# Two DRAM sums instead of three, four gathers to five adding transfers, and filler products on PE in the expert layers

## The chip, the core and the metric

One core of a Trainium2 chip runs the whole program. Its engines are PE (matrix products), DVE and ACT (elementwise work and reductions), POOL (which here mostly issues indirect transfers) and SP (which issues plain transfers). 16 DMA engines move the data of both. The metric is the device time of one execution in microseconds (us); lower is better.

## The reference, cut to what is computed

The input x is 2048 tokens of 256 values. The same expert layer stands before and after causal attention, with half its output added:

```
x = x + 0.5 * moe(layernorm(x))
x = x + attention(layernorm(x))       # 4 groups, 4 heads each, head size 128, RoPE
x = x + 0.5 * moe(layernorm(x))

moe: logits = x @ w_cls.T             # 32 experts and 32 "zero" experts
     scores = softmax(logits); the 8 highest of scores + bias are chosen
     w      = chosen scores, normalized, times 1.5
     each real expert takes its first 128 tokens: y = (silu(x Wg) * (x Wu)) Wd
     out    = sum of w * y over a token's chosen real experts, times (1 + sum of w of its zero experts)
```

## The kernel before

The program is written engine by engine with semaphores. `ffn` is called twice (layers 1 and 2), `attention` between them. x stays in SBUF as 16 tiles of 128 tokens.

**Opening of `ffn`.** SP writes zeros into a spare row block and, by `zero(a)` (L289), into three sums in DRAM (`acc_dram`, 2176 KB each). Then come the weights of the first four experts (`fetch(0)`, L284 and L286), the normalized rows (L301) and the scores (L305) into `row_dram`, and `fetch(1)`. Meanwhile PE transposes x in eight steps of two tiles (L456); ACT copies each out (`evict(q)`, L376); PE forms the logits (L444); ACT exponentiates a quarter of the tiles at a time (`exponent(q)`, L384); DVE finds the top 8 and writes masks, quarter by quarter. PE turns masks into ranks (L476 to L481). `keep_warm(n)` (L436) issues n products of an identity with ones, 512 columns wide, that nobody reads. From ranks DVE and PE find the token of each slot of each expert, eight experts a group (`pick`, L495; `place`, L503), and DVE writes `tok_index` (L729). The first gather waits for the rows and scores in DRAM and for the first group's `tok_index`.

**Loop over 32 experts.** For each expert POOL gathers 128 rows (`gather`, L334) into one of 12 places; PE transposes them (`turn`), DVE copies (L749), PE forms gate and up (L523), ACT and DVE form the activation, PE the down product (L534), ACT weighs it (`weigh`). The results of experts 0, 1, 2 and 4 stay in SBUF and are added through PE products (`sum_tile`). Those of the other 28 go by an adding indirect transfer (`scatter(n)`, L343) into DRAM sum `SUM_OF[n] = n % SUMS`. Each adding transfer waits for the landing of the one before it in the same sum, because two at once could lose an addition. POOL runs strictly in order: ten gathers (`AHEAD`), then for every expert e gather e+10 and the adding transfer of e. From expert 12 on a gather waits until its place is free. SP fetches weights of four experts at a time, 1.5 MB, each time PE is at a certain expert.

**Closing.** When all adding transfers of a sum have landed, SP loads it in four parts (L316); DVE adds each of its 16 tiles, scaled by `factor`, into x (L810). After sum 2 in layer 2 the parts of x are stored. Attention begins after a barrier.

Of the kernel before, what the change touches and what calls it, by code (L numbers as in the profile page):

```python
# [21 lines left out]
E, Z, K, CAP = 32, 32, 8, 128  # L22
# [6 lines left out]
NG = E // EG  # L29
HALF = NT // 2  # L30
QUARTER = NT // 4
ROWS_IN, ROWS_OUT, AHEAD = 12, 8, 10
FETCH = 4
RESIDENT = 20
COMBINED = (0, 1, 2, 4)
SCATTERED = [e for e in range(E) if e not in COMBINED]
SUMS = 3
SUM_OF = [n % SUMS for n in range(len(SCATTERED))]
PAIR = 2 * P
SUM_AT = [10 + m for m in range(NT)]  # L40
ON_POOL = NT // 2
# [134 lines left out]
def ffn(nc, n, c, sem, x, x_loaded, w, out):  # L176
# [11 lines left out]
    with top:  # L188
# [78 lines left out]
        def landed(n):  # L267
            return 16 * SUM_OF[:n + 1].count(SUM_OF[n])

# [6 lines left out]
        def _(sp):  # L276
# [11 lines left out]
            def zero(a):  # L288
                sp.dma_start(acc_dram[a].rearrange("(p t) m -> p t m", p=P),  # L289
                             c["zeros"][:, 0:M].unsqueeze(1).to_broadcast([P, ROWS_DRAM // P, M])).then_inc(acc_zeroed, 16)  # L290

            for a in range(SUMS):
                zero(a)
            fetch(0)
            for q in range(4):
                ts = slice(q * NT // 4, (q + 1) * NT // 4)
# [5 lines left out]
            for h in range(2):  # L302
                hs = slice(h * HALF, (h + 1) * HALF)
                sp.wait_ge(exp_done, (h + 1) * HALF)
                sp.dma_start(token_rows[:, hs, M:ROW], score[:, hs, 0:E]).then_inc(score_stored, 16)  # L305
            fetch(1)
            for i in range(2, E // FETCH):
                sp.wait_ge(gu_banked, (i - 2) * FETCH + 1)
# [16 lines left out]
        def _(pool):  # L325
# [29 lines left out]
            pool.wait_ge(spare_zeroed, 16)  # L355
            pool.wait_ge(xn_stored, 64)
            pool.wait_ge(score_stored, 32)
            for e in range(AHEAD):
                gather(e)
            pool.wait_ge(acc_zeroed, 16 * SUMS)  # L360
            for e in range(E):
                if e + AHEAD < E:
                    gather(e + AHEAD)
                if e in SCATTERED:
                    scatter(SCATTERED.index(e))

        @block.scalar
        def _(act):
# [26 lines left out]
            nc.scalar.activation(small[:, 1, :], small[:, 0, :], ACT.Sqrt).then_inc(root_done, 1)  # L395
            act.wait_ge(table_primed, 1)
            nc.scalar.activation(primed[:, :], c["spare"][:, :], ACT.Exp, scale=0.0).then_inc(table_primed, 1)
            exponent(0)
            evict(5)
            exponent(1)  # L400
            evict(6)
            evict(7)
            for q in range(2, 4):
                for t in range(ON_POOL + (q - 2) * QUARTER, ON_POOL + (q - 1) * QUARTER):
# [27 lines left out]
        def _(pe):  # L432
# [16 lines left out]
            for q in range(NT // 2):  # L449
                if first:  # L450
                    pe.wait_ge(x_loaded[q // 2], 16)
                if q >= 2:
                    pe.wait_ge(xt_copied, q - 1)
                for t in range(2):
                    for ch in range(MC):
                        ins = pe.transpose(xt_bank[q % 2][:, (t * MC + ch) * P:(t * MC + ch + 1) * P],  # L456
                                           x[:, 2 * q + t, ch * P:(ch + 1) * P], c["ident"][:, :])
                ins.then_inc(xt_banked, 1)
                if first and q == 0:
                    pe.wait_ge(cls_centred, 1)  # L460
                    for ch in range(MC):
                        ins = pe.transpose(lg[:, ch, :], wcls[:, ch * P:(ch + 1) * P], c["ident"][0:EZ, 0:EZ])
                    ins.then_inc(cls_banked, 1)
                if first and q == 1:
                    pe.wait_ge(cls_copied, 1)
                if q >= 1:
                    logits(q - 1)
            logits(NT // 2 - 1)

            if first:  # L470
                pe.wait_ge(c["late_made"], LATE_STEPS)
            for q in range(4):
                ts = slice(q * QUARTER, (q + 1) * QUARTER)
                keep_warm(8)
                pe.wait_ge(mask_ready, q + 1)
                pe.matmul(rank[:, ts, :], c["before"][:, :], mask16[:, ts, 0:E], start=q == 0, stop=False,  # L476
                          skip_group_check=True)
# [73 lines left out]
            keep_warm(10)  # L551
            pick(0)
            place(0)
            pick(1)
            place(1)
            turn(0)
            for e in range(E + 1):
                if e < E:
# [974 lines left out]
```

## Time and profile before

| | |
|---|---|
| median of three runs | 1664.1 us (1663.65 to 1666.55) |
| the profiled execution | 1666.37 us, of which 1664.6 us are the span |
| layer 1 | 0 to 169.1 us |
| attention | 169.4 to 1500 us |
| layer 2 | 1500.1 to 1664.6 us |
| busy over the span | PE 92%, DVE 76%, ACT 60%, POOL 24% |
| zero transfers (`ffn_acc_dram<-zeros`) | 6 of 2176 KB |
| adding transfers, gathers | 56, 64 |

Times in the profile are microseconds from the start of the span. An engine's row has its start, how long it was busy, the source line, the operation and what it writes and reads; in brackets the idle time before it and what ended it. PE's granted clock is a share of full speed: 1.00 is 2.4 GHz and 0.50 is 1.2 GHz. The time from a transfer's issue to its landing ends with the update of its semaphore. The busy shares are means over stages with different limits, so each stage is to be read by itself.

### The profile page before, as it was taken

The numbers are of one execution on the slowest core, as the hardware profiler recorded it, in microseconds if no ns is written. First come the engines' busy times: TensorE is split into PE (matmuls) and PEld (weight loads), VectorE is DVE, ScalarE is ACT, GpSimd is POOL, SyncE is SP. The second block draws the span as 40 slices with busy tenths as digits, with TensorE's granted clock in tenths as the row PEclk, the third lists the DMA queues.
The fourth block names the chain that finished last, engine by engine and source line by source line (L and its number), as shares of the span: only waits on it lengthen the run. The fifth ranks groups of instructions, "written<-read, shape, count | busy, mean of one in ns | idle before, by whom it ended". The sixth has DMA issues, their size and how long they took to land. (4 is left out here: it accounts for less than half of the span.)

```text
span 1664.6 us, 29128 instructions
## 1 busy us (share of the span) xinstructions
PE 1524.7 (92%) x9228; PEld 1286.5 (77%) x9228; DVE 1260.2 (76%) x2872; ACT 998.1 (60%) x2513; POOL 404.4 (24%) x339
## 2 busy tenths in 40 slices
PE   7792899999998999999989999999999999997890
PEld 6691588888886888888878888888788888885690
DVE  7554887878876878788778788887888887867654
ACT  4121767676766676766666667677767666754230
POOL 4773602020204020202140202011302011103782
PEclk9796999999999999999999999999999999998895
DMA  9887200000000000000000000000000000009788
GB/s 313 233 200 186 67 8 1 6 0 6 5 9 3 8 1 6 0 6 7 7 3 8 1 6 0 6 7 8 1 8 4 3 3 0 1 1 292 212 199 227
DMA packets 85252, 85.79 MB, mean 52 GB/s; under 512 B 8288, under 2 KB 82080, under 8 KB 85152
## 3 DMA queue, kind: packets, MB, share of 16 engines
q1 hardware_dynamic: 74016, 67.77, 13.0%
q0 software_dynamic: 11136, 16.78, 5.4%
q8 instruction: 51, 0.84, 0.2%
q14 instruction: 49, 0.40, 0.1%
HBM read 56.72 MB, written 27.82 MB: 51 GB/s over the span
## 5 line engine op out<-in xcount | busy, mean ns | idle before, releaser
L1313 PE MATMUL at_o<-at_pt,at_vv 128*128 128x512 f32 (+3 forms) x1920 | 496.9, 380 | 5.9 <-DVE at_pt L1461 5.4
L1286 PE MATMUL at_s<-at_kt,at_qt 128*128 128x512 f32 (+3 forms) x1920 | 482.1, 377 | 12.6 <-ACT at_prob L1188 10.3
L1195 ACT ACTIVATE at_pt<-at_t 128x512 fp32r<-128x512 f32 (+3 forms) x640 | 339.0, 537 | 240.5 <-PE at_t L1302 237.7
L1461 DVE TENSOR_TENSOR at_pt<-at_t,at_pt 128x512 fp32r<-128x512 f32 (+3 forms) x640 | 381.9, 606 | 110.5 <-ACT at_pt L1195 108.0
L1188 ACT ACTIVATE at_prob<-at_s,at_neg_max 128x512 f32<-128x512 f32 (+3 forms) x640 | 396.9, 627 | 113.9 <-DVE at_neg_max L1443 96.2
L1438 DVE TENSOR_REDUCE at_row_max<-at_s 128x1 f32<-128x512 f32 (+2 forms) x576 | 345.6, 618 | 82.1 <-PE at_s L1286 76.9
L1286 PEld LDWEIGHTS at_s<-at_kt,at_qt 128*128 128x128 f32 x1920 | 323.2, 191 | 55.1 <-ACT at_prob L1188 15.1
L1313 PEld LDWEIGHTS at_o<-at_pt,at_vv 128*128 128x128 f32 x1920 | 315.7, 190 | 53.0 <-DVE at_pt L1461 12.8
L1131 POOL TENSOR_TENSOR at_swapped<-at_swapped,at_sin 128x512 f32<-128x512 f32 x80 | 106.9, 1336 | 952.9 <-ACT at_swapped L1165 952.5
L1302 PE MATMUL at_t<-ident,at_prob 128*128 128x128 f32 x2176 | 331.0, 274 | 5.0 <-issue 3.6
L1302 PEld LDWEIGHTS at_t<-ident,at_prob 128*128 128x128 f32 x2176 | 262.8, 141 | 58.0 <-issue 6.7
L1188 ACT ACTIVATION_READ_ACCUMULATOR at_prob<-at_s,at_neg_max 128x1 f32 x640 | 133.4, 208 | 0.0
L1134 POOL TENSOR_TENSOR at_turned<-at_turned,at_swapped 128x512 f32<-128x512 f32 x80 | 111.0, 1388 | 77.1 <-DVE at_turned L1417 73.8
L1475 DVE SCALAR_TENSOR_TENSOR x<-at_t,at_inv_sum,x 128x256 f32<-128x256 f32 x256 | 110.4, 478 | 10.9 <-PE at_t L1327 10.6
L1327 PE MATMUL at_t<-at_wo,at_ot 128*128 128x256 f32 x768 | 111.4, 290 | 1.4 <-DVE at_ot L1465 1.4
L1327 PEld LDWEIGHTS at_t<-at_wo,at_ot 128*128 128x128 f32 x768 | 98.5, 191 | 3.5 <-DVE at_ot L1465 2.3
L1241 PE MATMUL at_s<-at_xt,at_wq 128*128 128x512 f32 x372 | 98.5, 400 | 0.0
L412 ACT ACTIVATE ffn_gate<-ffn_gu 128x128 f32<-128x128 f32 x64 | 17.7, 277 | 134.4 <-PE ffn_gu L523 134.4
L343 POOL DMA_INDIRECT ffn_acc_dram<-ffn_ys,ffn_tok_index x56 | 91.0, 1625 | 23.2 <-issue 11.9
L1165 ACT ACTIVATE at_swapped<-at_s 64x512 f32<-64x512 f32 x152 | 90.1, 593 | 8.5 <-PE at_s L1241 4.0
L523 PE MATMUL ffn_gu<-ffn_rows_t,ffn_wgu 128*128 128x128 f32 x512 | 76.6, 297 | 4.6 <-DVE ffn_rows_t L749 2.9
L749 DVE COPY ffn_rows_t<-ffn_xt 128x256 f32<-128x256 f32 x64 | 27.1, 424 | 70.0 <-PE ffn_xt L511 70.0
(210 smaller groups left out, 1463.8 us busy)
## 6 DMA issues: line engine op xcount, KB each, us to landing
ffn_wgu<-in_L_ffn_w_gate_up_dram SPq DMA_DIRECT2D x16, 1024.0 KB, 6.5
ffn_acc_dram<-zeros SPq DMA_DIRECT2D x6, 2176.0 KB, 16.2
ffn_acc<-ffn_acc_dram SPq DMA_DIRECT2D x24, 512.0 KB, 8.7
ffn_wd<-in_L_ffn_w_down_dram SPq DMA_DIRECT2D x16, 512.0 KB, 8.3
ffn_row_dram<-ffn_xn SPq DMA_DIRECT2D x8, 512.0 KB, 8.9
x<-in_L_attn_x_dram SPq DMA_DIRECT2D x4, 512.0 KB, 5.8
at_wq_raw<-in_L_attn_w_aq_dram SPq DMA_DIRECT2D x16, 128.0 KB, 2.1
at_wo_raw<-in_L_attn_w_ao_dram SPq DMA_DIRECT2D x16, 128.0 KB, 2.0
```

The source lines that it names most:

```text
L1131: pool.tensor_tensor(swapped[:, r, :], swapped[:, r, :], sin[:, cs], ALU.mult).then_inc(x_sin, 1)
L1134: pool.tensor_tensor(turned[:, r, :], turned[:, r, :], swapped[:, r, :], ALU.add).then_inc(x_turned, 1)
L1188: nc.scalar.activation(prob[(a // NB) % 2][:, a % NB, k0:k1], score_bank(a, ch)[:, 0:k1 - k0], ACT.Exp, bias=neg_max[:, a % STATS:a % STAT ...
L1195: nc.scalar.activation(pt[:, item_no(i, j) % SLOTS, 0, c0:], t_bank[bank_of(kind, (what, which))][:, c0:], ACT.Copy).then_inc(t_hi, 1)
L1241: ins = pe.matmul(x_bank(kind, which)[:, :], ws[:, wi, mc, :], xt[:, xi, mc, ch * BW:(ch + 1) * BW], start=m == 0 and mc == 0, stop=m == 2 ...
L1286: ins = pe.matmul(out, qt[:, qi, a * P:(a + 1) * P], kt[:, ki, k0:k1], start=m == 0, stop=m == 2 and ch < i)
L1302: ins = pe.transpose(bank[:, r * P:(r + 1) * P], prob[i % 2][:, r, j * P:(j + 1) * P], c["ident"][:, :])
L1313: ins = pe.matmul(o_bank[:, c0:], vv[:, vi, j, :], pt[:, slot, pi, c0:], start=m == 0 and j == 0, stop=m == 2 and j == NB * (i + 1) - 1)
L1327: ins = pe.matmul(bank[:, t * M:(t + 1) * M], ot[:, oi, tt * P:(tt + 1) * P], wo[:, wi, :], start=m == 0, stop=m == 2)
L1438: ins = dve.tensor_reduce(out, score_bank(a, ch)[:, 0:width], AX, ALU.max, negate=n == 1)
L1461: dve.tensor_tensor(pt[:, slot, 1, c0:], t_bank[bank_of(kind, (what, which))][:, c0:], pt[:, slot, 0, c0:].bitcast(F32), ALU.subtract).the ...
L1475: ins = dve.scalar_tensor_tensor(x[:, tt + t, :], bank[:, t * M:(t + 1) * M], inv_sum[:, tt + t:tt + t + 1], x[:, tt + t, :], ALU.mult, AL ...
```

## The change

- `SUMS` is 2. One zero transfer, four loads and 16 additions of DVE go in each layer. The adding transfers alternate between two sums.
- `GATHERED_AT` sets POOL's order: 14 gathers ahead of the first adding transfer (they were 14 too, since the four gathers e+10 of experts 0 to 3 came ahead of it), and then four gathers to every five adding transfers, in place of one to one. The wait for the zeros stands behind all 14.
- On ACT `evict(5)` and `evict(6)` each move ahead of the exponentials that they followed.
- On PE `keep_warm(4)` comes after each logit step from q = 4 on (four times), `keep_warm(8)` after `place(0)`, `keep_warm(4)` after `place(1)`, and the four `keep_warm(8)` among the ranks become `keep_warm(6)`.

```diff
-ROWS_IN, ROWS_OUT, AHEAD = 12, 8, 10
+ROWS_IN, ROWS_OUT = 12, 8
-SUMS = 3
+SUMS = 2
 SUM_OF = [n % SUMS for n in range(len(SCATTERED))]
+GATHERED_AT = [min(E, ROWS_IN + 2 + (4 * n + 2) // 5) for n in range(len(SCATTERED))]
...
-            for a in range(SUMS):
-                zero(a)
+            zero(0)
+            zero(1)
             fetch(0)
...
+            for a in range(2, SUMS):
+                zero(a)
             fetch(1)
...
-            for e in range(AHEAD):
+            for e in range(GATHERED_AT[0]):
                 gather(e)
             pool.wait_ge(acc_zeroed, 16 * SUMS)
-            for e in range(E):
-                if e + AHEAD < E:
-                    gather(e + AHEAD)
-                if e in SCATTERED:
-                    scatter(SCATTERED.index(e))
+            for n in range(len(SCATTERED)):
+                if n and GATHERED_AT[n] > GATHERED_AT[n - 1]:
+                    gather(GATHERED_AT[n] - 1)
+                scatter(n)
...
+            evict(5)
             exponent(0)
-            evict(5)
+            evict(6)
             exponent(1)
-            evict(6)
             evict(7)
...
                 if q >= 1:
                     logits(q - 1)
+                if q >= 4:
+                    keep_warm(4)
             logits(NT // 2 - 1)
...
-                keep_warm(8)
+                keep_warm(6)
                 pe.wait_ge(mask_ready, q + 1)
...
             pick(0)
             place(0)
+            keep_warm(8)
             pick(1)
             place(1)
+            keep_warm(4)
             turn(0)
```

On POOL, from the first gathers of layer 1 on (`ffn_rows` is a gather, `ffn_acc_dram` an adding transfer), before:

```order
L334 DMA ffn_rows<-ffn_row_dram,ffn_tok_index 128x288 x14
L343 DMA ffn_acc_dram<-ffn_ys,ffn_tok_index 2176x256
L334 DMA ffn_rows<-ffn_row_dram,ffn_tok_index 128x288 x2
L343 DMA ffn_acc_dram<-ffn_ys,ffn_tok_index 2176x256
L334 DMA ffn_rows<-ffn_row_dram,ffn_tok_index 128x288
L343 DMA ffn_acc_dram<-ffn_ys,ffn_tok_index 2176x256
L334 DMA ffn_rows<-ffn_row_dram,ffn_tok_index 128x288
L343 DMA ffn_acc_dram<-ffn_ys,ffn_tok_index 2176x256
```

and now:

```order
L337 DMA ffn_rows<-ffn_row_dram,ffn_tok_index 128x288 x14
L346 DMA ffn_acc_dram<-ffn_ys,ffn_tok_index 2176x256
L337 DMA ffn_rows<-ffn_row_dram,ffn_tok_index 128x288
L346 DMA ffn_acc_dram<-ffn_ys,ffn_tok_index 2176x256
L337 DMA ffn_rows<-ffn_row_dram,ffn_tok_index 128x288
L346 DMA ffn_acc_dram<-ffn_ys,ffn_tok_index 2176x256 x2
L337 DMA ffn_rows<-ffn_row_dram,ffn_tok_index 128x288
L346 DMA ffn_acc_dram<-ffn_ys,ffn_tok_index 2176x256
```

Gather 15 moved behind the second adding transfer, and at every fifth place two adding transfers now stand together.

On PE, in layer 1's logits (`ffn_xt` are the transposes, `ffn_lg`, `ffn_slot` and `ffn_gu<-wcls_t` the logits, `ffn_gu<-ones,ident` the filler products), before:

```order
L456 MATMUL ffn_xt<-ident,x 128x128 x4
L444 MATMUL ffn_lg<-wcls_t,ffn_xn_t 128x64 x4
L456 MATMUL ffn_xt<-ident,x 128x128 x4
L444 MATMUL ffn_slot<-wcls_t,ffn_xn_t 128x64 x4
L456 MATMUL ffn_xt<-ident,x 128x128 x4
L444 MATMUL ffn_slot<-wcls_t,ffn_xn_t 128x64 x4
```

and now:

```order
L458 MATMUL ffn_xt<-ident,x 128x128 x4
L446 MATMUL ffn_lg<-wcls_t,ffn_xn_t 128x64 x4
L438 MATMUL ffn_gu<-ones,ident 128x512 x4
L458 MATMUL ffn_xt<-ident,x 128x128 x4
L446 MATMUL ffn_slot<-wcls_t,ffn_xn_t 128x64 x4
L438 MATMUL ffn_gu<-ones,ident 128x512 x4
L458 MATMUL ffn_xt<-ident,x 128x128 x4
```

Four wide products came between a logit step and the next transposes, for which ACT's next copy waits.

On ACT, after the table for the exponentials is loaded (L397), before:

```order
L397 ACTIVATE ffn_primed<-spare 128x1
L384 ACTIVATE ffn_score,ffn_small<-ffn_lg,ffn_small 128x64 x4
L376 ACTIVATE ffn_xn_t<-ffn_xt 128x2x2x128
L384 ACTIVATE ffn_score,ffn_small<-ffn_lg,ffn_small 128x64 x4
L376 ACTIVATE ffn_xn_t<-ffn_xt 128x2x2x128 x2
```

and now:

```order
L399 ACTIVATE ffn_primed<-spare 128x1
L378 ACTIVATE ffn_xn_t<-ffn_xt 128x2x2x128
L386 ACTIVATE ffn_score,ffn_small<-ffn_lg,ffn_small 128x64 x4
L378 ACTIVATE ffn_xn_t<-ffn_xt 128x2x2x128
L386 ACTIVATE ffn_score,ffn_small<-ffn_lg,ffn_small 128x64 x4
```

The copies of transposes 5 and 6 moved ahead of the first and second quarter's exponentials.

## Rows read from the trace of the kernel before

**Rows 1.** Busy time by stretch: stretch, us, then PE, PEld, DVE, ACT, POOL, clock, DMA, GB/s

```profile
169.40:1500.10 1330.70, 1301.20 (x7744) 1095.48 (x7744) 1063.49 (x2209) 911.94 (x2276) 219.46 (x166) 0.99 0.02 6
1537.20:1637.70 100.50, 78.38 (x563) 69.93 (x563) 49.55 (x147) 24.05 (x64) 78.58 (x60) 0.89 0.80 189
```

**Rows 2.** Timeline of SP, then chain that ended last (start, us, what), opening of layer 2

```profile
1500.55 11.09 SPq L289 DMA_DIRECT2D ffn_acc_dram<-zeros  x3
...
1504.07 7.56 SPq L289
...
1529.22 7.02 DMA ffn_row_dram<-ffn_score
```

**Rows 3.** Timelines of PE, DVE and POOL (start, us, what, idle before), opening of layer 2

```profile
1516.59 3.62 PE L436 MATMUL ffn_gu<-ones,ident 128*128 128x512 bf16 x8
...
1528.20 0.29 DVE L680 TENSOR_SCALAR ffn_pos<-ffn_slot 128x128 int16<-128x128 f32 x1 [4.17 <-PE ffn_slot L481]
...
1534.69 0.16 DVE L729 SCALAR_TENSOR_TENSOR ffn_tok_index<-ffn_slot,ffn_filler 128x8 uint32<-128x8 f32 x1
...
1537.17 1.10 POOL L334 DMA_INDIRECT ffn_rows<-ffn_row_dram,ffn_tok_index  x1 [18.82 <-DMA ffn_row_dram<-ffn_score]
```

**Rows 4.** Timelines of PE, ACT, DVE and POOL, opening of layer 1

```profile
16.09 1.06 PE L456 MATMUL ffn_xt<-ident,x 128*128 128x128 f32 x4
...
14.73 0.60 ACT L376 ACTIVATE ffn_xn_t<-ffn_xt 128x512 f32<-128x512 f32 x1 [1.86 <-PE ffn_xt L456]
...
17.00 0.40 ACT L384 ACTIVATE ffn_score<-ffn_lg,ffn_small 128x64 f32<-128x64 f32 x1
...
38.76 0.16 DVE L729 SCALAR_TENSOR_TENSOR ffn_tok_index<-ffn_slot,ffn_filler 128x8 uint32<-128x8 f32 x1
...
43.60 1.21 POOL L334 DMA_INDIRECT ffn_rows<-ffn_row_dram,ffn_tok_index  x1 [17.00 <-issue]
```

**Rows 5.** A stretch ahead of layer 2's first experts (columns of rows 1); PE's timeline there

```profile
1537.00:1540.00 3.00, 2.19 (x16) 1.92 (x16) 0.61 (x3) 0.00 (x0) 2.22 (x3) 0.50 1.07 346
...
1542.92 2.05 PE L523 MATMUL ffn_gu<-ffn_rows_t,ffn_wgu 128*128 128x128 f32 x8 [0.61 <-DVE ffn_rows_t L749]
...
1557.39 1.16 PE L523 MATMUL ffn_gu<-ffn_rows_t,ffn_wgu 128*128 128x128 f32 x8 [0.15 <-DVE ffn_rows_t L749]
```

**Rows 6.** Timeline of POOL in both loops

```profile
64.38 2.55 POOL L343 DMA_INDIRECT ffn_acc_dram<-ffn_ys,ffn_tok_index  x1 [2.60 <-ACT ffn_ys L423]
...
88.02 1.58 POOL L343 DMA_INDIRECT ffn_acc_dram<-ffn_ys,ffn_tok_index  x1 [2.12 <-ACT ffn_ys L423]
...
1557.96 2.54 POOL L343 DMA_INDIRECT ffn_acc_dram<-ffn_ys,ffn_tok_index  x1 [1.94 <-ACT ffn_ys L423]
...
1579.93 1.59 POOL L343 DMA_INDIRECT ffn_acc_dram<-ffn_ys,ffn_tok_index  x1 [0.30 <-issue]
...
1585.01 0.99 POOL L334 DMA_INDIRECT ffn_rows<-ffn_row_dram,ffn_tok_index  x1 [0.30 <-issue]
...
1589.61 1.59 POOL L343 DMA_INDIRECT ffn_acc_dram<-ffn_ys,ffn_tok_index  x1 [0.36 <-issue]
...
1630.18 1.55 POOL L343 DMA_INDIRECT ffn_acc_dram<-ffn_ys,ffn_tok_index  x1 [0.30 <-issue]
```

**Rows 7.** SP's fetches; landings of L343 in 1579.5:1581 and 1589.2:1591; POOL's waits for landings

```profile
1579.14 0.37 SPq L284 DMA_DIRECT2D ffn_wgu<-in_L_ffn_w_gate_up_dram  x1
...
1589.11 0.37 SPq L284 DMA_DIRECT2D ffn_wgu<-in_L_ffn_w_gate_up_dram  x1
...
DMA to landing us min/median/max: 8.9/8.9/8.9
...
DMA to landing us min/median/max: 7.7/7.7/7.7
...
POOL ffn_acc_dram L343 <- DMA ffn_acc_dram<-ffn_ys,ffn_tok_index: 0.9, 3, 0.3
```

**Rows 8.** Chain that ended last, at the last landing (start, us, what); DVE's timeline

```profile
1633.89 3.81 DMA ffn_acc_dram<-ffn_ys,ffn_tok_index
...
1641.71 19.34 DVE L810 SCALAR_TENSOR_TENSOR x<-ffn_acc,ffn_factor,x 128x256 f32<-128x256 f32 x48 [17.58 <-DMA ffn_acc<-ffn_acc_dram]
```

## Prediction, written before the changed kernel was timed

> **What bounds the kernel now.** I read the stretches first [rows 1]. Attention, from 169.4 to 1500.1 us, is 1331 us with a PE clock of 0.99, and the change touches nothing in it. All that can move lies in the two expert layers, 169 and 164 us long. Each has three parts: an opening up to the first gather (43.6 and 37.1 us), a loop over 32 experts up to the landing of the last adding transfer (101.8 and 100.5 us), and a closing sum (24.0 and 26.9 us). In layer 2's loop POOL is busy 78.6 of 100.5 us [rows 1], and 0.30 us of overhead stands before each of its 60 transfers [rows 6]; that makes 97. So in the loop it is POOL's queue that ends last, not PE.
>
> In the opening the reader is to look for what the first gather waits for. In layer 2 SP issues three zero transfers in 11.09 us, then weights, rows and scores; the last score transfer lands at 1536.24, and the gather follows at 1537.17 [rows 2, 3]. But the second condition of that gather, the token index, is written at 1534.85, only 1.4 us before [rows 3]. In layer 1 the two are further apart: index at 38.92, gather at 43.60 [rows 4]. In the closing DVE adds 48 tiles without a pause, 19.34 us, from 4.0 us after the last landing [rows 8].
>
> **The closing sum.** 16 of 48 additions go: 16 x 19.34/48 = 6.45 us per layer. They are on the path, since DVE is the only one at work and the loads keep ahead of it. Second, which transfer is last in which sum: with three sums the last one (number 27) is in sum 0, so all loads wait for it. With two sums, sum 0 ends with number 26 and its load starts one transfer earlier, 1.55 + 0.30 = 1.86 us [rows 6]. What is late next is the second sum's load; it is issued as transfer 27 lands, 6.45 us of additions lie between, and DVE starts 4.0 us after the landing that lets a load go [rows 8]: covered. Together -8.3 us per layer, **-16.6**.
>
> **The opening, layer 2.** One zero transfer less is 2.2 MB of some 10.5 MB in a stretch where the DMA engines are 0.97 to 1.0 busy: SP's issuing of the third one took 7.56 of the 11.09 us [rows 2]. Then the index chain decides. DVE waits 4.17 us for PE's rank products, because PE's 8 filler products took 3.62 us at half clock: PE had idled for `evict(5)`, which stood behind `exponent(0)` [rows 3]. Now `evict(5)` stands ahead, PE gets four products after each of four logit steps, and the fillers shrink from 8 to 6. PE is then ready when the last mask is (1524.03). I take 3.7 of the 4.17 us, since `exponent(0)` starts one copy later and a part of that may reach DVE. Index at 1531.1, gather at 1532.0 to 1533 if the scores have landed, as the missing 7.56 us allow: -4.6 us. PE's first experts run at half clock (2.05 us for eight products against 1.16 later) [rows 5]. With 8 and 4 fillers in the holes after `place` the clock should stay up: some 0.9 to 1.0 us less in each of three experts. This takes away the 1.94 us for which the first adding transfer waited [rows 6]. First adding transfer: -4.6 - 1.8 = **-6.4**.
>
> **The opening, layer 1.** Here DVE's chain from the first exponential to the last mask has no gap, and PE runs cold: the sixth group of transposes starts at 16.09, `exponent(0)` at 17.00 [rows 4]. Four products of 512 columns at half clock (3.62/8 x 4 = 1.8 us) now stand ahead of those transposes, and `evict(5)` ahead of `exponent(0)`: transposes at 17.9 to 18.9, then the copy (0.60), so exponentials start at 19.4 instead of 17.0. The index slips by 2.4 to 2.7 us to 41.6, the gather comes at 42.5 instead of 43.60. The zero transfer buys 4.7 us, the products eat all but 1.1. With the higher clock the 2.60 us wait of the first adding transfer goes too [rows 6]: -1.1 - 2.7 = **-3.8**.
>
> **The order of gathers.** The same 32 gathers and 28 adding transfers are issued, 1.28 and 1.89 us apiece with overhead [rows 6]. The 14 first gathers are the same too. After that four gathers go with five adding transfers, where it was one with one. Moved work costs nothing on POOL as long as it never idles. In layer 1 it does: adding transfer 6 waits for PE's expert 10 until 88.02 [rows 6], before as after, and now two more gathers (2 x 1.28) are still to come behind it: **+2.1** after what is hidden. PE gets its rows later, the last gather has six adding transfers behind it (11 us), and gather to weighted result takes 9: still covered.
>
> **The new wait.** An adding transfer waits for the landing of the one before it in its sum: two back now, three back before. All that is queued behind it on POOL waits along, gathers included; PE has 5 to 20 us of rows ahead and isn't held. Three back is 3 x 3.17 = 9.5 us, and no wait of POOL on such a landing was longer than the ordinary 0.3 us [rows 7]. Two back is 6.35 us, or 5.07 where no gather lies between (two places in five). A landing in quiet takes 3.8 us [rows 8], but behind a weight fetch far more: the one issued at 1589.61, 0.5 us after the fetch of 1589.11, takes 7.7 us (8.2 after the fetch's issue); the one of 1579.93, 0.8 us after its fetch, takes 8.9 (9.7) [rows 6, 7]. I take 8.9 us after the fetch, between both. The first adding transfer comes anywhere from 0 to 3.2 us after the fetch. The wait two later is then 8.9 + 0.3 less that, less the spacing: on average 1.3 us with two gathers between, 2.5 us with one, weighted 1.8 us. Five fetches fall into each loop; in layer 1 two of the waits hide under that for expert 10. Among the last six adding transfers every second one waits 3.81 + 0.3 - 2 x 1.86 = 0.4 us: 0.8. Layer 1: 3 x 1.8 + 0.8 = **+6.2**; layer 2: 5 x 1.8 + 0.8 = **+9.8**. Ends: only the 0.8 per layer, or 4.1 us (a spacing of 5.07 met at once by each fetch) for each fetch.
>
> The row says that a transfer of POOL's queue behind a fetch of SP's queue comes out about with the fetch's end. The Trainium skill (DMA: Bandwidth & Descriptors, "SWDGE vs HWDGE vs iDMA") says that each DMA engine goes round-robin between the queues of software and hardware descriptors. By that rule the small transfer would pass in turns with the big one and be through in about twice its quiet time, and the waits would be near nil, which is the first rival; the measured 7.7 and 8.9 us don't agree with it, so the sum goes by the rows.
>
> **Sum.** -16.6 - 6.4 - 3.8 + 2.1 + 6.2 + 9.8 = -8.7 us. The profiled execution took 1666.4 us, 2.3 above the median of the three runs shown: 1657.7 there, **1655.4** as a median.
>
> **The rivals.**
> Waits near nil: with fewer POOL transfers under way each lands sooner, and the scatter pattern may fall between the fetches. Eight waits of 1.8 us go: -14.4, so **1641**. For it: the quiet landing of 3.8 us leaves 1.3 us of room. Against: both rows behind fetches.
> Slower by the landings: an adding transfer that waited for a fetch is issued just ahead of the next one, since PE asks for a fetch each 10 us (1579.14, 1589.11), and the pattern locks with only two adding transfers per fetch. Eight waits of 4.1 instead of 1.8 us: +18.4, so **1674**. It decides from an average wait of some 3 us per fetch on.
> The opening brings nothing: layer 1's exponentials start late, the clock falls again in the holes, and the scores in layer 2 land no sooner as SP must wait for the normalized rows. Then 9.2 of the 10.2 us of the openings are missing: **1664.6**. For it: DVE's unbroken chain in layer 1. Against: PE's idle stretches in layer 2 are just where the products go.
> The change doing less than it says isn't likely: with two sums the third loop of zeros is empty, and POOL's order is written out.
>
> **How the numbers follow.** The forecast 0.50 (own range 1648 to 1663), waits near nil 0.15, slower 0.15, nothing from the opening 0.20. The range reaches to the first rival and most of the way to the slow one: 1641 to 1671. A measurement here tells 0.2%, 3.3 us. Faster than 1660.8: 0.85 of the forecast, the first rival, 0.1 of the last, 0.60. Slower than 1667.4: the slow rival and a third of the last, 0.22. Between: 0.18.
>
> **What would show it.** DVE's additions of the closing 32 in 12.9 us, starting some 2.1 us after the last landing. First gather near 42.5, and 5 us after layer 2 starts less than now. A clock of 1.0 from 1535 to 1548 (moved). POOL idle before adding transfers "until DMA" some 15 us in both layers, in pieces of 1 to 4 us right behind fetches: under 3 us gives the first rival, over 25 us the slow one. It would be wrong if attention's 1331 us moved, or if PE's loop were starved by late gathers.

## The result, and the profile after

| | before | after |
|---|---|---|
| median, us | 1664.2 (1661.81 to 1668.65, 20 runs) | 1670.5 (1662.35 to 1674.46, 20 runs) |
| a second set on another occasion (the last experiment) | 1665.0 | 1669.1 (1667.7 to 1671.34, 7 runs) |
| after / before | | 1.0033, interval 1.0024 to 1.0042 |

The forecast was 1655.4; the kernel became slower by 6.3 us, and lies at the upper end of the range. Its runs spread over 12 us, those of before over 7. The first profiled execution of the changed kernel took 1664.12 us, 6.4 below its median, and doesn't show what a usual run does. It was profiled a second time; that execution took 1669.86 us, near the median, and it stands for "after" below. Against the profiled execution of before (1666.37 us):

| part, us | before | after | change | forecast |
|---|---|---|---|---|
| layer 1: start to first adding transfer | 64.4 | 63.2 | -1.2 | -3.8 |
| layer 1: from there to the last landing | 81.0 | 93.9 | +12.9 | +8.3 |
| layer 1: closing | 23.7 | 16.2 | -7.5 | -8.3 |
| attention | 1330.8 | 1323.0 | -7.8 | 0 |
| layer 2: start to first adding transfer | 58.1 | 56.8 | -1.3 | -6.4 |
| layer 2: from there to the last landing | 79.7 | 95.6 | +15.9 | +9.8 |
| layer 2: closing | 23.3 | 16.0 | -7.3 | -8.3 |
| sum, with -0.2 of rest | | | +3.5 | -8.7 |

Layer 2 is counted from attention's last addition, 1499.9 us before and 1496.3 after.

Three things differ from the forecast: the loops lose 10.7 us more, the openings give 7.7 less, and attention, which the change doesn't touch, gives 7.8. The closings give 1.8 less.

**Stretches.** Three stretches of after (us, PE, PEld, DVE, ACT, POOL busy, clock, DMA share, GB/s): attention, layer 2 from the first gather to the last landing, and a piece of its opening. They answer to [rows 1, 5].

```profile
173.40:1496.30 1322.90, 1297.45 (x7744) 1092.03 (x7744) 1062.53 (x2209) 911.55 (x2276) 219.42 (x166) 1.00 0.02 6
1529.50:1648.70 119.20, 89.36 (x572) 76.54 (x570) 50.33 (x149) 24.05 (x64) 77.61 (x60) 0.86 0.64 152
1533.00:1535.00 2.00, 1.03 (x7) 0.48 (x6) 1.02 (x5) 0.00 (x0) 1.39 (x3) 0.50 0.37 115
```

The stretch from first gather to last landing is 119 us in place of 100.5, with as much of POOL's work in it (77.6 us against 78.6). PE's clock stands at 0.50 shortly ahead of the first experts, as before.

**The loop.** POOL's timeline in layer 2 (start, us, what, idle before), then SP's fetches there, then the landing of the transfer of 1576.19. They answer to [rows 6, 7].

```profile
1569.64 1.68 POOL L346 DMA_INDIRECT ffn_acc_dram<-ffn_ys,ffn_tok_index  x1 [3.62 <-DMA ffn_acc_dram<-ffn_ys,ffn_tok_index]
...
1576.19 1.60 POOL L346 DMA_INDIRECT ffn_acc_dram<-ffn_ys,ffn_tok_index  x1 [0.30 <-issue]
...
1579.42 1.56 POOL L346 DMA_INDIRECT ffn_acc_dram<-ffn_ys,ffn_tok_index  x1 [0.30 <-issue]
1586.17 1.59 POOL L346 DMA_INDIRECT ffn_acc_dram<-ffn_ys,ffn_tok_index  x1 [5.19 <-DMA ffn_acc_dram<-ffn_ys,ffn_tok_index]
...
1595.24 1.56 POOL L346 DMA_INDIRECT ffn_acc_dram<-ffn_ys,ffn_tok_index  x1 [2.97 <-DMA ffn_acc_dram<-ffn_ys,ffn_tok_index]
```

```profile
1576.20 0.37 SPq L285 DMA_DIRECT2D ffn_wgu<-in_L_ffn_w_gate_up_dram  x1
...
1586.18 0.37 SPq L285 DMA_DIRECT2D ffn_wgu<-in_L_ffn_w_gate_up_dram  x1
```

```profile
DMA to landing us min/median/max: 9.3/9.3/9.3
```

The adding transfer of 1576.19 leaves as SP fetches (1576.20) and lands 9.3 us later, at 1585.44. Transfer 8, two later, waits for it 5.19 us and starts at 1586.17. At 1586.18 SP fetches again, so transfer 8 lands late too, and transfer 10 waits 2.97 us. Over the whole program the waits of POOL for such landings are (us in total, times, longest):

```profile
POOL ffn_acc_dram L346 <- DMA ffn_acc_dram<-ffn_ys,ffn_tok_index: 35.1, 14, 5.2
```

Two of the 14, of 1.2 us each, are transfer 2 of each layer. The profile puts them down to a landing, but that had come 1.6 and 2.1 us earlier, and the result of its expert only 0.28 us earlier: they are waits for results. The other twelve make 32.8 us, less the ordinary 0.3 each 29.2 us, where [rows 7] had none. In layer 2 four of them, of 3.3, 4.9, 2.7 and 3.0 us, come from transfers issued beside fetches.

**The closing.** The chain that ended last, at layer 2's end (start, us, what), and DVE's additions; they answer to [rows 8].

```profile
1638.46 3.75 DMA ffn_acc_dram<-ffn_ys,ffn_tok_index
...
1642.25 0.69 issue
1642.94 3.72 DMA ffn_acc_dram<-ffn_ys,ffn_tok_index
```

```profile
1651.53 1.67 DVE L816 SCALAR_TENSOR_TENSOR x<-ffn_acc,ffn_factor,x 128x256 f32<-128x256 f32 x4 [13.25 <-DMA ffn_acc<-ffn_acc_dram]
1653.38 11.30 DVE L816 SCALAR_TENSOR_TENSOR x<-ffn_acc,ffn_factor,x 128x256 f32<-128x256 f32 x28 [0.18 <-DMA ffn_acc<-ffn_acc_dram]
```

32 additions take 1.67 and 11.30 us, 13.0 in all, and start 2.9 us after the last landing (1648.67). The chain also shows the end of the loop: transfer 24 landed at 1642.21, and 0.73 us passed before transfer 26 started. The same 0.73 stands between landing and start at 1585.44 and 1586.17, and in all twelve waits.

**The openings.** SP's zero transfers, POOL's first gather, and DVE's and PE's rows in layer 2; they answer to [rows 2, 3, 5].

```profile
1496.94 3.55 SPq L290 DMA_DIRECT2D ffn_acc_dram<-zeros  x2
```

```profile
1529.51 1.22 POOL L337 DMA_INDIRECT ffn_rows<-ffn_row_dram,ffn_tok_index  x1 [12.93 <-DVE ffn_tok_index L735]
```

```profile
1521.97 0.29 DVE L686 TENSOR_SCALAR ffn_pos<-ffn_slot 128x128 int16<-128x128 f32 x1 [0.47 <-PE ffn_slot L485]
```

```profile
1527.91 0.19 PE L507 MATMUL ffn_slot<-own,ffn_spread 128*128 128x8 f16 x1 [0.97 <-DVE ffn_spread L724]
1527.96 3.57 PE L438 MATMUL ffn_gu<-ones,ident 128*128 128x512 bf16 x8
1531.32 2.16 PE L499 MATMUL ffn_slot<-ffn_vals,ffn_hot_hi 128*128 128x64 f16 x16
...
1540.39 2.08 PE L527 MATMUL ffn_gu<-ffn_rows_t,ffn_wgu 128*128 128x128 f32 x8 [0.52 <-DVE ffn_rows_t L755]
```

DVE's wait for the ranks fell from 4.17 to 0.47 us, and the gather comes 33.2 us after the layer's start in place of 37.3. But from 1524 on PE has holes like the 0.97 us ahead of `place(0)`, the clock falls at 1526.8, and the eight fillers behind `place(0)` take 3.57 us at half clock. They stand ahead of `pick(1)` and of the first transposes, and the first expert's gate and up products still take 2.08 us each time.

### The profile page after: what moved, and what is told of

The parts are those of the page before. It is cut to its first block and busy times, and to the rows that moved or that the text cites. A ratio compares the mean times of both kernels' runs of the same rounds, so it can differ in the third digit from the quotient of the medians.

```text
span 1662.3 us, 29168 instructions
## 1 busy us (share of the span) xinstructions
PE 1535.7 (92%) x9268; PEld 1289.4 (78%) x9268; DVE 1244.3 (75%) x2840; ACT 999.3 (60%) x2513; POOL 404.6 (24%) x339
## 6 DMA issues: line engine op xcount, KB each, us to landing
ffn_acc_dram<-zeros SPq DMA_DIRECT2D x4, 2176.0 KB, 13.7
```

## The experiments

Every kernel was timed beside the kernel before on the same chip. "Idle" is POOL's idle time from the first adding transfer on, beyond 0.3 us each. Loops, idle and closing come from one profile of each kernel; the two profiles of the changed kernel (experiment 15) differ by 2.1 and 2.7 us in their loops, so a difference of that size between single profiles isn't clear.

**1. Three sums again.** The changed kernel with `SUMS = 3`; **2. two sums alone**, the kernel before with `SUMS = 2`; **3. the changed kernel with the old opening.**

```diff
-SUMS = 2                      # 1, from after
+SUMS = 3
-SUMS = 3                      # 2, from before
+SUMS = 2
-            evict(5)           # 3, from after: order of ACT and fillers as before
             exponent(0)
+            evict(5)
...
```

> The changed kernel with three sums again; its gather order, fillers and copies stay. Theory (the two-sum waits are the loss): POOL's loop from the first adding transfer to the last landing falls from 91.8 and 92.9 us back to 79 to 83 us, because the wait is for a landing three back. The closing grows by 7.5 us a layer again. Net about -24 + 15 = -9 us against the changed kernel, near 1662 us. Rival (the order, four gathers to five adding transfers, is the loss): the loops stay at 89 us or more, and the time rises to some 1680 us.

> The kernel before with two sums and nothing else. Theory: loops of 92 us or more, since one-to-one order leaves 11 adding transfers alone at the end, where every second one waits 0.85 us, and the landings behind fetches cost as much as in the changed kernel; +13 a layer, -7.5 a layer in the closing: 1664 + 11 = 1675 us. Rival (order is the loss): loops near 82 us, 1654 us.

> The changed kernel with the opening of the kernel before on PE and ACT: no fillers after the logits, eight among the ranks, none after place, copies behind the exponentials. Theory: in layer 2 the index comes 3.5 us later again and the first adding transfer with it, layer 1 is nearly the same: +2 to +4 us against the changed kernel, 1673. Rival (the fillers run at half clock on the path and cost what they give): no change, 1670 or below.

| | median | ratio | loops | idle | closing |
|---|---|---|---|---|---|
| 1 | 1663.7 | 0.9991 [0.9982, 1.0000] | 81.9, 80.4 | 2.9, 1.7 | 23.8, 23.5 |
| 2 | 1669.2 | 1.0026 [1.0017, 1.0035] | 90.5, 92.8 | 11.8, 11.5 | 16.5, 13.2 |
| 3 | 1674.7 | 1.0065 [1.0052, 1.0079] | 93.5, 95.3 | 14.5, 16.3 | 15.9, 16.3 |

Two sums alone make the loops 9.5 and 13.1 us longer; with three sums again they are nearly as they were. So the loss comes with waiting two back in place of three, and it is larger than the gain in the closing. The 1675 us expected for 2 was too much: 1669.2. 3 against 2 gives the order of gathers: with two sums the medians are 5.6 us apart, the loops 3.0 and 2.5 us, and POOL's idle time 2.7 and 4.8 us, so in these profiles the order costs its time as longer waits of POOL; with three (1) the loops are 0.9 and 0.7 us longer than before. Three differs from the changed kernel by the opening only and is 4.2 us slower than it, by which the opening seemed worth something. Its first adding transfers start at 61.7 and 56.8 us, though, against 63.2 and 56.8: no later. So the 4.2 us don't come from there; 8 to 13 show where they are.

**4. Nothing fetched in the loop**, and **6. half fetches.** 4 fetches weights for 12 experts only, and the other 20 use those again, which leaves part of the computation out. 6 fetches two experts at a time, as far ahead as before.

```diff
-            for i in range(2, E // FETCH):                    # 4
-                sp.wait_ge(gu_banked, (i - 2) * FETCH + 1)
-                fetch(i)
+            sp.wait_ge(gu_banked, 1)
+            fetch(2)
...
-FETCH = 4                                                     # 6
+FETCH = 2
...
-            for i in range(2, E // FETCH):
-                sp.wait_ge(gu_banked, (i - 2) * FETCH + 1)
+            for i in range(4, E // FETCH):
+                sp.wait_ge(gu_banked, (i - 4) * FETCH + 1)
```

> The changed kernel with the weights of the first 12 experts only: the fetches of experts 12 to 31 are left out, and those experts compute with the weights of experts 0 to 11. Theory (landings are late because they come out with a fetch): no adding transfer takes over 5 us to land after the third fetch, POOL's waits for landings fall to the pairs without a gather between, under 4 us a loop, and the loops to 82 to 84 us. Rival (landings are late by POOL's own traffic): landings of 6 to 9 us remain and the loops stay near 92 us.

> The changed kernel with weights fetched two experts at a time (0.75 MB), twice as often, with the same lead. Theory (an adding transfer behind a fetch comes out with the fetch): landings behind a fetch fall from 7 to 9 us to about 5 to 6, so two back (6.4 us) is no wait any more; POOL idles 3 to 6 us in a loop where it idled 13 to 14, loops of 82 to 85 us, 1654 to 1658. Rival (the bytes per time decide, not the size of the piece): twice as many shorter waits, loops near 90 us, no change.

4: 1647.4 us, 0.9895 [0.9877, 0.9913], two runs; loops 82.8 and 82.7, idle 4.0 and 4.1, none of it a wait for a landing but in the tail. 6: 1657.6 us, 0.9949 [0.9936, 0.9963]; loops 86.3 and 89.4, idle 7.2 and 9.2. Landings of the adding transfers in layer 2 of 4 (1575 to 1600 us), and of two of 6 beside a fetch:

```profile
DMA to landing us min/median/max: 3.8/3.8/3.9
```

```profile
DMA to landing us min/median/max: 4.7/4.9/5.1
```

Without fetches every landing in this stretch takes 3.8 us (3.6 to 3.9 in both loops, the first of each aside). Of the transfers issued from 0.9 us ahead of a fetch to 1.5 us behind it, those of 6 take 4.1 to 6.3 us to land, and those of the changed kernel, beside a whole fetch, 6.6 to 9.3 in its two profiles. The wait is the fetch's.

**11. Half fetches in the kernel before**, the control of 6 (the edit of 6, with eight semaphores for the fetches, used twice over).

> The kernel before with weights fetched two experts at a time and nothing else. Theory (half fetches helped the changed kernel, 1657.6 against 1670.5, only because landings behind them come sooner; the kernel before waits three back and never for a landing): 1663 to 1665, ratio within 0.2% of 1. Rival (smaller fetches help by themselves, through weights or rows that come sooner): 1655 to 1660.

1664.9 us against 1664.8, 0.9998 [0.9988, 1.0008], idle 0.6 and 0.2, landings beside a half fetch 4.8 to 7.2 us. Smaller fetches bring nothing by themselves; they help only where a transfer waits two back.

**5. Longer fillers**, to hold the clock in the holes: 14 behind `place(0)`, 4 behind `pick(1)`, 4 behind `place(1)`.

```diff
-            keep_warm(8)
+            keep_warm(14)
             pick(1)
+            keep_warm(4)
             place(1)
```

> The changed kernel with 14 fillers after the first place (was 8), 4 more between the second pick and its place, 4 behind it. In the changed kernel the clock fell at 42.0 and 1523.4, in holes of 1.3 and 0.97 us that the fillers left. Theory: with the holes filled the clock stays at 1.00 through the first experts, expert 0's rows are copied no later, experts 1 to 3 come 1 us sooner each, and the first adding transfer at 60 us in layer 1 (was 62.7) and 2 to 3 us sooner in layer 2. The loops are unchanged, so 4 to 6 us less than the changed kernel's 1670.5. Rival (clock falls anyhow, the fillers run at half clock): 3 to 5 us more per layer on the path, 1676.

1667.7 us (1662.03 to 1675.03), 1.0006 [0.9994, 1.0018]. Its profiled execution lies 7 us above its median, so only the opening is read in it: the clock fell at 36.5 all the same, the first expert's rows were copied at 47.8 (46.9 in the changed kernel), and the first adding transfer started at 62.7 (63.2). So up to the first adding transfer what the fillers delay they give back in clock, and no more. The whole kernel is faster than the changed one all the same: its ratio to before is 1.0006 where that one's is 1.0033 [1.0024, 1.0042] and, a second time, 1.0028, by these ratios some 4 us. Its one profile, at the slow end of its runs, doesn't show where; this stays open.

**7. Sum 0 ends early.** The kernel before, three sums, but from transfer 22 on only sums 1 and 2 alternate. Sum 0 is loaded and added while the last six transfers run. The third zero transfer goes behind the third fetch, and POOL waits for it only ahead of its first transfer into sum 2.

```diff
-SUM_OF = [n % SUMS for n in range(len(SCATTERED))]
+SUM_OF = [n % SUMS if n < 22 else 1 + n % 2 for n in range(len(SCATTERED))]
-            for a in range(SUMS):
-                zero(a)
+            zero(0)
+            zero(1)
...
                 fetch(i)
+                if i == 2:
+                    zero(2)
...
```

> The kernel before with three sums used otherwise: adding transfers 0 to 21 rotate over three sums, so that each waits for one three back while the fetches run; 22 to 27 alternate between sums 1 and 2, so sum 0 is complete six transfers before the end, and its load and 16 additions lie beside the rest of the loop. The zeros of sum 2 are written after the third fetch. Theory: gathers start as with two sums (39.8), loops 81 plus some 2.5 us for pairs at the end, closing 16 us: about -3 + 2.5 - 7.5 = -8 us a layer, 1648 us. Rival (DVE or the load of sum 0 disturbs the loop, or the late zeros do): closing above 20 us or loop above 86, 1660 or more.

**9. The same with half fetches.**

> The kernel with three sums of which the first takes no transfer after number 21 (1657.4 us), now with weights fetched two experts at a time. Theory (a landing takes as long as what is left of the fetch ahead of it): the transfers that wait two back near the end are released sooner, and the loops of 86.6 and 87.6 us lose 1 to 2 us each: 1654 to 1656. Rival (what holds them is the 2 MB load of the first sum, not a fetch): loops as before, 1657 to 1658, and the one wait of 4 to 5 us near the end of each loop stays.

7: 1657.4 us, 0.9946 [0.9933, 0.9960]; loops 86.6 and 87.6, closing 14.7 and 13.6. 9: 1657.9 us, 0.9956 [0.9942, 0.9970]; loops 86.1 and 85.2, closing 14.3 and 16.3. POOL's last rows in layer 2 of 7, and SP's loads of the sums:

```profile
1622.22 1.55 POOL L347 DMA_INDIRECT ffn_acc_dram<-ffn_ys,ffn_tok_index  x1 [1.09 <-DMA ffn_acc_dram<-ffn_ys,ffn_tok_index]
1628.79 1.55 POOL L347 DMA_INDIRECT ffn_acc_dram<-ffn_ys,ffn_tok_index  x1 [5.01 <-DMA ffn_acc_dram<-ffn_ys,ffn_tok_index]
...
1633.24 1.55 POOL L347 DMA_INDIRECT ffn_acc_dram<-ffn_ys,ffn_tok_index  x1 [1.01 <-DMA ffn_acc_dram<-ffn_ys,ffn_tok_index]
```

```profile
1619.66 21.19 SPq L318 DMA_DIRECT2D ffn_acc<-ffn_acc_dram  x11
```

Sum 0's 2 MB load is issued at 1619.66, and the transfers issued at 1619.58 and 1622.22 land 8.5 and 7.2 us later, as late as beside a fetch: one wait of 5.01 us. The rival of experiment 9 holds: half fetches move nothing, and a long wait near the end stays (4.5 and 3.6 us); the load delays it. The early end still wins, since it takes the 16 additions out of the closing and the wait two back comes only after the fetches. It wins less than the 16 us expected: against the profile of before, loop and closing together are 3.4 and 1.9 us shorter, and another 3.0 us of 7's gain come from the openings (first adding transfer 63.2 and 56.3 us after the layer's start, before 64.4 and 58.1), where the third zero transfer is out of the way.

**8. The new opening alone**, on the kernel before: its ACT order and fillers.

> The kernel before with only the new opening: copies ahead of the exponentials, four fillers after four logit steps, six among the ranks, 8 and 4 after place. Theory: with three zero transfers SP's queue, not the index, lets the first gather go, so it comes at 43 and 37 us as before; the fillers behind place run at half clock and delay expert 0 by 0 to 1 us. 0 to +2 us, 1664 to 1666. Rival (the opening is what gains): -3 us or more, 1661.

1660.3 us, 0.9960 [0.9946, 0.9973]. First adding transfer at 65.2 and 58.8 us, no sooner than before (64.4, 58.1); loops 80.8 and 81.2. Up to the last addition the layers are 0.5 and 2.2 us longer than before, attention is 6.3 us shorter. The median is 5.6 us below that of before in the same set (1665.8), and attention alone accounts for that. **10** puts that opening on 9.

> As e9, with the new fillers and the new order on ACT. Theory A (the opening's own gain of 3.9 us, 1660.3 against 1664.2, adds to the other): e9 less 3.9, some 1651. Theory B (in the profile of that kernel both layers were no shorter, 169.5 and 163.4 us against 169.1 and 161.2 up to the last addition, and only attention was, so the gain comes and goes with attention's clock drops): within 1.5 us of e9 in the layers, and the median differs only by where attention's clock falls, between -4 and +1.

1653.1 us, 0.9934 [0.9917, 0.9950], 4.8 us below 9, while attention differs by 5.5 (1324.4 against 1329.9) and the layers by 0.6 the other way.

**12 and 13. The opening untouched, PE's program longer.** In all eight profiles with the new opening (15 counted in) attention took 1322.5 to 1324.7 us, in all six without it 1329.7 to 1330.8. These two put 20, or 8, narrow products at the end of each layer's PE program in the kernel before, where PE has nothing to do.

```diff
                 if e in SUM_AT:
                     sum_tile(SUM_AT.index(e))
+            for _ in range(20):                               # 8 in the other
+                ins = pe.matmul(gu_bank[0][:, 0:P], c["ident16"][:, :], c["ones16"][:, :], start=True, stop=True)
+            ins.then_inc(kept_warm, 1)
```

> The kernel before with 20 narrow products (128 columns) at the end of each layer's PE program, where PE has nothing else to do; the opening, the sums and the loop are untouched, and 20 is the number by which the changed kernel's PE program is longer ahead of attention. Theory (the place of attention's instructions in PE's program decides whether a second idle stretch follows the one at two group edges): the stretches of 1.1 to 2.1 us 'issue' ahead of the first products of L1302's line are gone, attention takes 1324.5 us in the profile, the median is 4 to 6 us below the kernel before, 1658 to 1660. Rival (something in the new opening itself, such as the clock it hands over, does it): attention 1330 us, median 1664.

> As e12 with 8 products in place of 20. If the place of the instructions decides, attention is again at one of the two levels (1324.5 or 1330 us), and which one tells how far they have to move; if any shift at all did it, 1324.5; if neither, 1330 and a median of 1664.

20: 1659.1 us, 0.9956 [0.9939, 0.9972]. 8: 1660.1 us, 0.9969 [0.9957, 0.9982]. The opening is what it was (first gather 43.4 and 43.9, 38.4 and 37.1). PE's timeline at the first of two edges between groups of attention, before and with 20:

```profile
536.59 0.95 PE L1286 MATMUL at_s<-at_kt,at_qt 128*128 128x512 f32 x3 [2.65 <-ACT at_prob L1188]
539.64 1.11 PE L1302 MATMUL at_t<-ident,at_prob 128*128 128x128 f32 x4 [2.10 <-issue]
```

```profile
535.27 1.40 PE L1289 MATMUL at_s<-at_kt,at_qt 128*128 128x512 f32 x3 [2.59 <-ACT at_prob L1191]
536.47 1.05 PE L1305 MATMUL at_t<-ident,at_prob 128*128 128x128 f32 x4
```

And stretches: the low clock behind that edge before and with 20, attention with 20 and with 8.

```profile
538.60:545.20 6.60, 5.56 (x21) 4.77 (x22) 2.07 (x5) 3.13 (x9) 0.00 (x0) 0.50 0.01 2
```

```profile
167.70:1492.30 1324.60, 1299.15 (x7744) 1093.74 (x7744) 1062.98 (x2209) 913.22 (x2276) 219.74 (x166) 1.00 0.02 6
535.60:539.00 3.40, 3.40 (x15) 2.99 (x14) 1.50 (x3) 1.08 (x4) 0.00 (x0) 0.50 0.01 2
```

```profile
169.40:1493.70 1324.30, 1298.82 (x7745) 1093.53 (x7745) 1063.04 (x2210) 913.17 (x2277) 219.75 (x167) 1.00 0.02 6
```

Before, PE idles 2.65 us at the edge, works 0.95 us and idles another 2.10 us for which the trace shows no releaser; then the clock stays at 0.50 for 6.8 us. With more products ahead in its program the second idle stretch is gone and the low clock lasts 3.4 us. The same happens at the edge near 868 us. Attention is 6 us shorter though no instruction of it differs. The low stretches also sort the profiles with a short attention: the two of the changed kernel and that of 14 have only one of 3.4 us, and attention takes 1322.5 to 1323.0 us; the others have two, or in 8 one of 6.8, and take 1324.2 to 1324.7.

**14. Both gains together**: 7 with the 8 products of 13.

> The kernel of e7 (before's order, three sums of which the first ends at transfer 21) with the 8 narrow products of e13 at the end of each layer's PE program. If both gains are real and apart: 7.0 us (e7) and 5 us (e13), 1652 to 1654, attention 1324.5 and loops near 87 with 7 us of POOL's idle time. If the first gain hides the second: 1657.

1650.2 us (1648.39 to 1651.5), **0.9909 [0.9893, 0.9926]**: the fastest complete kernel here, 14.9 us below the kernel before in the same set. Attention 1322.5, loops 85.8 and 85.0. DVE's additions at the end of layer 2:

```profile
1619.12 1.67 DVE L817 SCALAR_TENSOR_TENSOR x<-ffn_acc,ffn_factor,x 128x256 f32<-128x256 f32 x4 [5.55 <-DMA ffn_acc<-ffn_acc_dram]
1621.74 5.09 DVE L817 SCALAR_TENSOR_TENSOR x<-ffn_acc,ffn_factor,x 128x256 f32<-128x256 f32 x12 [0.95 <-DMA ffn_acc<-ffn_acc_dram]
1633.52 12.88 DVE L817 SCALAR_TENSOR_TENSOR x<-ffn_acc,ffn_factor,x 128x256 f32<-128x256 f32 x32 [6.70 <-DMA ffn_acc<-ffn_acc_dram]
```

16 additions lie ahead of the last landing (1626.94 is the last transfer's start), and 32 remain.

**15. The changed kernel again**, for a profile of a usual run.

> The changed kernel unchanged, to see another execution. Theory (the waits for landings lock differently from run to run): a profile near 1670 has attention at 1323 to 1325 as before and the surplus in the loops, 95 to 98 us with 15 to 18 of POOL's idle time. Rival (attention's level changes from run to run): loops as in the first profile, 92 to 93, and attention near 1330.

1669.1 us in 7 runs, 1.0028 [1.0017, 1.0039]. The first and the second profiled execution side by side: loops 91.8 and 92.9 with idle 12.7 and 14.2, then 93.9 and 95.6 with 14.8 and 16.7; first adding transfer 62.7 and 56.9 against 63.2 and 56.8; attention 1322.5 against 1323.0. Of the 5.8 us between the two spans 4.8 lie in the loops and 0.5 in attention, so the difference is mostly one of waits for landings. One loop came out below the 95 to 98 us of the theory, one within.

## Why the prediction was wrong, step by step

- **The closing sum** held: -7.5 and -7.3 us against -8.3. The 13.0 us of additions are the 12.9 forecast; they start 2.9 us after the last landing, not 2.1.
- **The new wait** had the right mechanism and the wrong size, and this is the step that turned the sign. Forecast: 3 or 5 waits of 1.8 us and 0.8 in the tail. In layer 2 it was four waits of 3.5 us on average and 1.6 in the tail (15.5 us against 9.8), in layer 1 four of 3.0 and 1.5 (13.7 against 6.2). Together that is 13.2 us more than forecast, and turns -8.7 into +4.5. Three terms were too small. From a landing to the start of the transfer that waited for it I took 0.3 us, the ordinary distance on POOL; it is 0.73, in each of the twelve waits. I averaged over where the transfer falls, 0 to 3.2 us behind the fetch; but the four transfers of layer 2 whose landings were waited for were issued 0.50 us ahead of a fetch, with one (twice, 0.01 us ahead) and 0.65 us behind one, and in layer 1 it was 0.50 and 0.07 ahead, 0.78 and 0.73 behind. One of them in each layer, transfer 8, had itself waited and was issued with the next fetch (1586.17 and 1586.18), as the slow rival described; whether the waiting brings them together isn't shown. That rival had the number of waits right, eight; it priced them at 4.1 us, and 3.3 are paid. And the two waits of layer 1 that I hid under expert 10's weren't hidden: transfer 6 no longer waited for expert 10 at all (0.30 us idle before it, where it was 2.12), and the waits came on top.
- **The order of gathers.** "PE has 5 to 20 us of rows ahead and isn't held" was wrong. PE's waits for gathers in the whole program (us, times, longest) are

```profile
PE ffn_xt L515 <- DMA ffn_rows<-ffn_row_dram,ffn_tok_index: 24.0, 16, 2.9
```

  and before

```profile
PE ffn_xt L511 <- DMA ffn_rows<-ffn_row_dram,ffn_tok_index: 4.0, 2, 3.1
```

  From expert 20 on its rows are mostly copied 0.5 us after the gather's landing. Each wait of POOL delays the gathers behind it too, and four gathers to five adding transfers use up what was ahead. It isn't what ends last (from expert 20 on the results lie 3.3 us and more before their transfers), so starving PE alone doesn't explain the loss. The +2.1 us that the forecast had for this order in layer 1 was 0.9 with three sums, and 0.7 in layer 2, where it had none; with two sums 3 against 2 has 5.6 us in the medians and some 2.5 to 3 a loop in the profiles, about the spread of two profiles of one kernel. It shows there as more idle time of POOL; why the waits grow with this order isn't shown.
- **The opening, layer 2.** The rank wait went as forecast (3.7 of 4.17 us), the gather came 4.1 us sooner (forecast 4.6). What failed is "the clock should stay up": it fell at 1526.8 and rose at 1543.9, as the last rival said. From gather to the first expert's copy it now takes 7.3 us, where it took 5.2: the fillers at half clock stand in between. With 0.5 us more between expert 3's result and the first adding transfer, 1.3 of 6.4 us are left.
- **The opening, layer 1.** The forecast had the fillers at half clock (1.8 us for four) delaying the transposes. PE was already at full clock (it rose at 14.7 us in place of 19.6), four took 1.03 us, and nothing slipped: the gather came at 40.1, not at 42.5. The gain was then lost behind it in the same way as in layer 2. Experiment 8 gives the opening's own worth up to the first adding transfer with three zero transfers: none (+0.8 and +0.7 us); 3 against the changed kernel gives it with two: none either (61.7 and 56.8 us without it, 63.2 and 56.8 with it). The 1.2 us of the changed kernel come from the missing zero transfer; 2 alone had 61.1 and 57.6.
- **Attention** was "would be wrong if it moved", and it moved, by -7.8 us in these profiles and some 6 in experiments 12 and 13. This was luck for the number: it brought the result nearer to the forecast for a reason that the forecast didn't have. So the changed kernel's loss is hidden in part: without this its median would by my estimate (1670.5 and 6 to 8) stand at 1676 to 1678, and experiment 3, which hasn't got it, has 1674.7. The slow rival's 1674 is near for the right mechanism and with one error against another: its sum still held the opening's 10 us and the cheap order of gathers.
- **The rule of the Trainium skill** in the prediction (DMA: Bandwidth & Descriptors, "SWDGE vs HWDGE vs iDMA": a DMA engine takes the queues in turns) was worked out wrongly. Twice the quiet 3.8 us is 7.6, and that gives waits of some 1.5 us for a transfer issued with its fetch (7.6 + 0.3 - 6.35), not near nil, and almost the 7.7 us of [rows 7]; so those rows didn't speak against it as clearly as the prediction says. 4, 6 and 11 do: beside a half fetch it is 4.1 to 7.2 us (median 5.3 in 6 and 5.9 in 11), beside a whole one 6.6 to 9.3 in the changed kernel. The landing goes with the size of the fetch, where the rule as the prediction worked it out, twice the quiet time, has one value for both.

## What to carry to other kernels

Where transfers wait for each other's landing, the price of one place less isn't the quiet landing against the spacing; it was here the landing beside the largest transfer of the other queue, plus the 0.7 us until the waiter starts, and once in each loop the waiter met the next large one. Keep the depth while the large transfers run and give it up only at the end, where a sum that is done early can be added under the rest. Work put in a hole to hold the clock is to be priced at the clock that it will run at: here eight fillers took 3.57 us at half clock and 1.89 at full, and delayed what followed them. And compare the untouched stretches of two profiles before a gain is put down to an edit: here 6 us came from nothing but more products ahead of attention in PE's program.

## What the runs showed of the hardware that I had not expected

- The number of PE's instructions ahead of a loop changed the loop's time. The six kernels with as many products ahead of attention as the kernel before (it and 2, 3, 7, 9, 11) had the second idle stretch at two edges, 1.1 to 2.1 us; the eleven profiles of kernels with 8 to 30 more had none. Attention's own instructions are the same in all. In the stretch of the gap the trace shows transfers of the instruction queues (packets, MB, share; before, 533 to 540 us):

```profile
q8 instruction: 2, 0.03, 2.3%
q14 instruction: 4, 0.03, 1.6%
```

  Experiment 12 has as many of them at that edge (531 to 538 us), without the gap:

```profile
q8 instruction: 2, 0.03, 2.4%
q14 instruction: 4, 0.03, 1.5%
```

  The Trainium skill (Runtime: NRT & Kernel Launch, "Instruction fetch mechanics") says that instructions are fetched in blocks one after the other and that a taken branch to a place outside of the blocks at hand waits for a fetch. Attention's loop turns at these edges, and a loop head that stands shortly ahead of a block's end would need a second fetch: that fits both stretches. With equal transfers at both edges the trace doesn't tie the gap to a fetch, and where the block ends lie wasn't measured, so this cause is argued, not shown; what is shown is that more products ahead of attention remove the gap.
- What such gaps cost: in the kernel before the gaps of 2.10 and 1.52 us come with low clocks of 6.8 us each, where 12 and 13 have 3.4, and attention is 6.2 and 6.5 us longer in all. All six kernels with the gaps have 6.8 us at both edges; of the others only 8 has it, at one.
- An adding transfer issued in the same instant as a fetch of 1.5 MB, or up to 0.9 us before it (transfer 8 of the first profile, 1581.94, fetch 1582.79), lands as late as one behind it: 6.6 to 9.3 us in the two profiles of the changed kernel, against 3.8.
